# Attention with gated feed-forward: batches that end with each unit, another order of the diagonal steps, and row sums split by block

### What does this kernel compute?

```python
xn = _layernorm(x)
q = (xn @ Wq).reshape(b, t, KV, G, D); k = (xn @ Wk).reshape(b, t, KV, D); v = (xn @ Wv).reshape(b, t, KV, D)
scores = jnp.einsum('bqhgd,bkhd->bhgqk', q, k) * scale
scores = jnp.where(causal_mask, scores, -jnp.inf)
w = jax.nn.softmax(scores, axis=-1)
y = jnp.einsum('bhgqk,bkhd->bqhgd', w, v)
s = y.reshape(b, t, H * D) @ Wo
g = _silu(xn @ W.T + b + lora_update)        # the two experts with the highest gate logits
out = x + s * g
```

### What was edited?

In blocks behind the first, the order of the steps puts all four diagonals directly behind full step 0, where before they took turns with full steps 1 and 2. The batches of rounds that TensorE issues together hold two rounds as before, but a batch is closed with each unit, and as every unit has an odd number of rounds its last one stands alone. Which steps' sums TensorE takes is set by block: in block 1 it leaves the fourth diagonal to VectorE, in block 2 the third and fourth but takes full step 7, and in block 3 it takes full step 11 in place of 8.

```diff
         def order(j):
-            full, d = list(range(TT * j)), TT * j
-            if not j:
-                return list(range(TT))
-            return [0, d, 1, d + 1, 2, d + 2, d + 3] + full[3:]
+            d = TT * j
+            return [0, d, d + 1, d + 2, d + 3] + list(range(1, d)) if j else list(range(TT))
 
         BATCH = 2
-        EXTRA = (8,)
+        DIAG_ON_PE = ((3,), (1, 2), (1,), (1, 2, 3))
+        FULL_ON_PE = {2: (7,), 3: (11,)}
...
         def sum_on_pe(k):
             _, j, i = steps[k]
-            return diag(k) >= (1 if j else TT - 1) or (j == NB - 1 and i in EXTRA)
+            return diag(k) in DIAG_ON_PE[j] or i in FULL_ON_PE.get(j, ())
...
         N_ROUNDS = len(rounds)
+        batches = [[0]]
+        for m in range(1, N_ROUNDS):
+            n = len(batches[-1])
+            if n == BATCH or last_of_unit(rounds[m - 1][-1]):
+                batches.append([m])
+            else:
+                batches[-1].append(m)
...
-            for m in range(0, N_ROUNDS + BATCH, BATCH):
-                for e in range(first_event[min(m, N_ROUNDS)], first_event[min(m + BATCH, N_ROUNDS)]):
-                    scores(e)
-                for n in range(max(0, m - BATCH), m):
+            for b in range(len(batches) + 1):
+                if b < len(batches):
+                    for e in range(first_event[batches[b][0]], first_event[batches[b][-1] + 1]):
+                        scores(e)
+                for n in batches[b - 1] if b else []:
                     for k in rounds[n]:
                         values(k)
                     if last_of_unit(rounds[n][-1]):
                         end_sums(rounds[n][-1])
```

### Where does the old version spend its time?

The page is one execution under the profiler, slowest core; times in us unless marked ns, Lnnn a source line. Parts: engine busy times, 40 slices in busy tenths (PEclk is TensorE's granted clock), DMA queues, the critical chain, the costliest instruction groups (busy, mean ns, idle before and its releaser), DMA issues.

```text
span 532.4 us, 8732 instructions
## 1 busy us (share of the span) xinstructions
PE 512.0 (96%) x3326; PEld 314.6 (59%) x3326; DVE 382.4 (72%) x452; ACT 345.1 (65%) x694; POOL 116.4 (22%) x100
## 2 busy tenths in 40 slices
PE   6999999999998999999999999999999999998997
PEld 6788888888883453544453544453544453536885
DVE  6476274364253888997788997788997788996554
ACT  3432332423307889897888897888997888995330
POOL 1560000020002330302330302330302330317440
PEclk9899999999999999999999999999999999998999
DMA  7890320601797202016302015202010000022552
GB/s 219 317 332 4 131 68 0 196 1 51 201 214 157 63 2 60 1 35 147 62 1 62 1 38 145 62 1 61 1 47 16 1 1 1 1 87 97 179 172 99
DMA packets 23578, 44.38 MB, mean 83 GB/s; under 512 B 2768, under 2 KB 3792, under 8 KB 23120
## 3 DMA queue, kind: packets, MB, share of 16 engines
q1 hardware_dynamic: 23536, 43.82, 29.4%
HBM read 28.87 MB, written 14.94 MB: 82 GB/s over the span
## 4 chain that ended last, share of the span: by engine, by line
PE 87%; DVE 6%; ACT 3%; DMA 1%; issue 1%; SPq 0%; DVEq 0%; ACTq 0%
PE banks L710 26%; PE banks L734 22%; PE banks L617 11%; PE banks L634 10%; PE banks L767 9%; PE banks L731 4%; ACT prob L560 3%; PE banks L744 3%; PE banks L587 2%; DVE acc L1001 2%; DMA g_all<-in_wq 1%; DVE sumT L1009 1%; PE banks L603 1%; DVE stats L810 0%; DVE meanvar L817 0%
## 5 line engine op out<-in xcount | busy, mean ns | idle before, releaser
L560 ACT ACTIVATE prob<-banks 128x512 f32<-128x512 f32 (+1 forms) x560 | 274.7, 618 | 47.8 <-PE banks L710 45.8
L1001 DVE TENSOR_TENSOR acc<-acc,prob 128x2048 f32<-128x2048 f32 (+1 forms) x84 | 198.0, 2357 | 14.1 <-ACT prob L560 5.7
L710 PE MATMUL banks<-q_stack,k_stack 98*128 98x512 f32 (+1 forms) x560 | 154.5, 412 | 0.2
L710 PEld LDWEIGHTS banks<-q_stack,k_stack 98*128 98x128 f32 x560 | 99.1, 187 | 86.7 <-ACT prob L560 58.0
L734 PE MATMUL banks<-prob,v_all 128*32 128x512 f32 (+3 forms) x1280 | 137.1, 533 | 7.4 <-DVE sumT L1009 7.4
L477 POOL TENSOR_SCALAR_AFFINE_SELECT prob<-prob 128x512 f32<-128x512 f32 x64 | 69.7, 1101 | 277.7 <-ACT prob L560 277.7
L734 PEld LDWEIGHTS banks<-prob,v_all 128*32 128x32 f32 x1280 | 35.1, 109 | 64.0 <-issue 32.4
L1001 DVE TENSOR_TENSOR acc<-prob 128x2048 f32<-128x2048 f32 (+1 forms) x16 | 34.4, 2148 | 4.3 <-ACT prob L560 4.3
L1009 DVE STREAM_TRANSPOSE sumT<-banks 128x512 f32<-128x512 f32 x16 | 11.5, 717 | 30.7 <-PE banks L744 30.7
L731 PE MATMUL banks<-prob,ones 128*32 128x128 f32 (+3 forms) x352 | 28.4, 394 | 0.0
L634 PE MATMUL banks<-wT_h,xT_h 128*128 128x512 f32 x64 | 25.8, 404 | 0.0
(11 more groups left out here) (140 smaller groups left out, 590.0 us busy)
## 6 DMA issues: line engine op xcount, KB each, us to landing
q_stack<-q_scr SPq DMA_DIRECT2D x48, 256.0 KB
x_re<-in_x SPq DMA_DIRECT2D x4, 1024.0 KB, 6.0
out<-o_st SPq DMA_DIRECT2D x16, 256.0 KB, 2.0
x_all<-in_x SPq DMA_DIRECT2D x3, 1024.0 KB, 14.9
k_stack<-k_scr SPq DMA_DIRECT2D x12, 256.0 KB, 6.9
x_all<-in_x SPq DMA_DIRECT2D x4, 256.0 KB, 3.5
g_all<-in_wq SPq DMA_DIRECT2D x1, 1024.0 KB, 7.7
g_all<-in_wT SPq DMA_DIRECT2D x1, 1024.0 KB, 13.1
```

Source lines behind the costliest of these rows:

```text
L560: a(p[:, g0:g1, c0:c0 + TB - first_q(k)], score_out(e), ACT.Exp, scale=SCALE).then_inc(S["exp_done"], 1)
L710: last = mm_(score_out(e), k_stack[h % 2][:, i * P:(i + 1) * P], q_stack[j][:, g0:g1, first_q(k):TB], start=True, stop=True)
L1001: v.tensor_tensor(to[:, :, q0:TB], before[:, :, q0:TB], p[:, :, c0:c0 + TB - q0], ALU.add).then_inc(S["added"], 1)
```

### How fast was the old version?

| what | value |
|---|---|
| device time, median of 3 | 536.8 us |
| the profiled execution: its own time, its span | 534.11 us, 532.4 us |
| TensorE matmuls busy | 512.0 us, 96% |
| VectorE busy | 382.4 us, 72% |
| ScalarE busy | 345.1 us, 65% |
| GpSimd busy | 116.4 us, 22% |
| chain that ended last, by engine | TensorE 87%, VectorE 6%, ScalarE 3% |
| chain, scores (line 710) | 26% |
| chain, values (line 734) | 22% |
| exponentials (line 560) | x560, 274.7 us busy, 618 ns mean |
| full additions (line 1001, the larger group) | x84, 198.0 us busy, 2357 ns mean |
| mean granted TensorE clock | 0.994 of full speed |

### What did the forecast say?

Attention was taken as bound by TensorE, almost without a gap, so only its waits and added work count. The terms -7.4, +1.8, +2.5 and -1.7 us sum to -4.8 us, giving 532.0 us, range 528.8 to 536.0.

### What happened to the run time?

Run time went down by 0.64%.

The changed kernel takes 532.78 us (median of 20 runs) against 536.32 us for the kernel before (median of 20): a ratio of 0.9936, 95% interval 0.9919 to 0.9954, so 3.4 us less (2.5 to 4.3). The forecast was 532.0 us.

A forecast was written before the change was run, and what follows sets the result against it.

The forecast's parts named there:

- That only TensorE's waits and added work count: In attention TensorE works almost without a gap, ScalarE close behind: both need 4.03 us for two full steps.
- The waits for the transpose: At unit ends, twice a head, values wait 0.93 us for VectorE's transpose of the sums; this goes, -7.4 us.
- about 2 us of scores: With the last round alone, this much score work stands behind every closing sum, so the 0.93 us waits go.
- Two more batches a head: On TensorE, 20 batches for 18 in a head, each new one costing about 0.22 us, together +1.8 us.
- The closing sums of the first block: TensorE comes there about 0.75 us sooner than VectorE, almost without slack, can follow: +2.5 us over the heads.
- The end of the last unit: Closing sums at the very end waited 2.06 us for VectorE; most goes with TensorE summing the last full step, -1.7 us.
- The rival: Bunched diagonals make VectorE late at other blocks' closing sums, 0.9 us for 16 units, 14 us, leaving 539; slower 0.09.

### Why was the prediction right on the time, and which of its terms failed?

The kernel is 3.4 us faster, 532.78 us in the median, where 532.0 us was forecast. The main cause is that TensorE no longer stands idle behind a closing sum: the 7.4 us for which value matmuls waited for VectorE's transpose of the sums (eight times 0.93 us) fell to zero. But the runs show that this is only half of the reason. With the new batches alone, the waits were gone too and the kernel took as long as before (ratio 0.9995, 0.9968 to 1.0022; 79.51 us a head against 79.50). With the new order of the steps and the new split of the sums but the old batches, it also took as long as before (1.001, 0.9984 to 1.0037; 79.75 us). Together they give 78.54 us a head.

The batches take away 1.4 us of idleness a head. Without the new order and split, 1.4 us comes back inside rows that show no wait: 1.03 us in the groups of scores and 0.66 us in the values, less 0.24 us in the sums. With them only 0.45 us comes back. Part of the difference is late exponentials: with every exponential halved, the scores of the two kernels (the new batches alone, and the whole change) came from 0.58 to 0.10 us apart. The values came only from 0.49 to 0.35 us apart. With whole exponentials 0.2 us of that is one place in a head where TensorE, inside a row of values, waits for a mask that GpSimd finishes late, 2.34 us in place of 0.63, beside an addition on VectorE; what makes the 0.35 us that stayed was not tried. The order by itself is worth 0.45 us a head on top of the batches, the split nothing without the order, and another 0.52 us with it.

Step by step:

- That only TensorE's waits and added work count, because it works almost without a gap: right. Of a head of 78.54 us it is shown idle for 0.45 us.
- The waits for the transpose, -7.4 us: right to the tenth. The cover is thinner than the "about 2 us of scores" behind every closing sum: behind the one that ends a head stand three scores, 1.00 us, and that is just enough.
- Two more batches a head, about 0.22 us each, +1.8 us: right in size. The four kinds of TensorE's work grew by 0.45 us a head, 1.8 us in all. The place was wrong: it was put down to the values, which grew by 0.17, and 0.45 fell to the scores. A group of eight scores with nothing to wait for takes 2.04 us and one of four 1.12, which makes about 0.2 us for each further group. The size held only because the order and the split came along: with the batches alone it was 1.45 us a head.
- The closing sums of the first block, where VectorE had almost no slack, +2.5 us: the wait came as foreseen, its size is right by luck. It was put at 0.75 us, which four times would be 3.0; it is 0.45 us in each of the three later heads, 1.4 us in all. In the first head it grew from 1.39 to 2.47, which makes the total +2.4, but that growth cost nothing: from the first score to the start of these sums 11.39 us passed before and 11.31 us now, a new wait of 0.45 us for a mask included. VectorE's last addition ended 11.3 us after the first score in both kernels; TensorE, with four scores fewer in front, merely came there sooner.
- The end of the last unit, -1.7 us: this step failed. "With the last full step summed on TensorE most of that goes": the wait was 2.06 us before and is 2.02 us now, so that the term is 0.0. The prediction took all of it for VectorE's own lateness, but VectorE's last addition is longer by 1.07 us there, as GpSimd is at work beside it; in the kernel before it was longer by 0.98. The rest, about 1 us, is VectorE being behind: TensorE indeed sums the last full step, but the order puts the diagonals first, and VectorE is left with one full addition after another, 2.40 us from start to start, behind TensorE's 2.02 us a step. In the other heads the scores of the next unit cover that; in the last unit nothing does.

The changed kernel's timeline of VectorE, GpSimd and TensorE at that place (start, length, instructions, [idle before]):

```profile
474.56 4.60 POOL L491 TENSOR_TENSOR y_s0l<-yT,y_s0h 128x512 fp32r<-128x512 f32 x2 [21.67 <-ACT y_s0h L575]
474.64 3.36 DVE L1008 TENSOR_TENSOR acc<-acc,prob 128x2048 f32<-128x2048 f32 x1
478.05 0.16 PEld L750 LDWEIGHTS banks<-acc,ones 128*32 128x32 f32 x8 [2.92 <-DVE acc L1008]
478.05 0.64 PE L750 MATMUL banks<-acc,ones 128*32 128x512 f32 x4 [2.02 <-DVE acc L1008]
```

The addition starts 0.08 us behind GpSimd's subtraction and takes 3.36 us; the one before it, alone, took 2.29:

```profile
472.24 2.29 DVE L1008 TENSOR_TENSOR acc<-acc,prob 128x2048 f32<-128x2048 f32 x1
```

In the kernel before it was the same: the subtraction starts at 477.34, and the addition at 477.53 us takes 3.27.

```profile
477.53 3.27 DVE L1001 TENSOR_TENSOR acc<-acc,prob 128x2048 f32<-128x2048 f32 x1
```

Where the addition starts first, it is not longer. With the new batches and split but the old order, the subtraction starts 0.42 us behind it, the addition takes 2.29 us, and the last closing sums wait 0.43 us. Of the 1.6 us between that wait and the 2.02, 1.07 us is thus the meeting and about 0.5 us the order. No run moved the subtraction by itself.

- The rival, closing sums late in all blocks at 0.9 us each and 539 us: it didn't come. In the later heads only the first block's closing sums wait, and what it feared, VectorE adding full steps one after another more slowly than TensorE takes them, shows only in the very last unit. With the split of the sums left as before, block 2's wait too, by 0.36 us, so the split is what keeps them clear.

Head by head, from the first score on, the stretch became 0.94, 0.96, 1.00 and 1.04 us shorter, 3.94 together: each head is freed of 1.86 us and gives back between 0.8 and 0.9. The forecast was 4.8 us less, and 3.4 were timed. That the time came within 0.8 us of the forecast is in part luck: without the failed term the sum would have been 3.1 less, in which the closing sums count for 2.5 where 1.4 was lost, and the kernel before, 536.8 us in three runs, is 536.32 in twenty.

### What carries over to other kernels?

A wait that a profile shows can be traded for one that it doesn't: compare the pitch from row to row, kind by kind, over a stretch that repeats, and not only the idle time. When batches of a two-engine pipeline are cut differently, look at which short and long steps come to stand in one batch, for the order of the steps and the split of the sums decided here whether 1.4 us or 0.45 us of a freed 1.4 us was given back. And a helper engine that is slower per step than the pace-setter needs a cover at the very end, where there is no next unit.

### What did the runs show of the hardware?

An addition on VectorE with two inputs in SBUF (128x2048, float32) takes 2.29 us alone and 3.36 us when a GpSimd subtraction has started 0.08 us earlier, 1.07 us longer. It goes the other way too: a GpSimd mask that takes 0.63 us by itself took 2.34 us when it started 0.45 us behind such an addition, which kept its 2.29 us. By the Trainium skill, "SBUF — State Buffer", section "SBUF: two separate sides", the two engines share a port pair as an exclusive lock, which a VectorE operation with two SBUF inputs also asks for, and whichever starts first holds it for its instruction. The traces agree in that the later starter was the one delayed, both times.

Groups of score matmuls (98 rows by 512 columns) have a pace of their own: with exponentials halved, eight still took 2.04 us and four 1.12 us. With whole exponentials eight take 2.18 us, so that only 0.11 to 0.14 us of it is waiting on the ring of six banks.
